# Four more raw buffers for the value chunks, constant rows by DMA, and look-up steps moved into the heads of an attention and any-precision FFN layer

## The chip, the cores and the metric

One Trainium2 chip, all 8 cores, each with the same program on its own data and no exchange between them. The metric is the device time of the slowest core, in microseconds; the number for a kernel is the median of its runs. The engines are TensorE (PE, with its weight loads PEld), VectorE (DVE), ScalarE (ACT), GpSimd (POOL) and SyncE (SP), which here only issues DMAs.

## The reference

Input x is 4 x 512 tokens x 1024. The layer is pre-norm:

```python
x = x + attention(layernorm(x))      # 32 heads of 32, causal softmax, biases, output projection
x = x + ffn(layernorm(x))            # one linear layer with looked-up weights
# attention
q, k, v = h @ Wq.T + bq, h @ Wk.T + bk, h @ Wv.T + bv
att = softmax(where(causal, q @ k.T / sqrt(32), -inf)); out = (att @ v) @ Wo.T + bo
# ffn: weight (o, i) is entry lut[o, code], the code packed as bit planes in qweight
w_l = dequant_kbit(qweight, lut4, 4); w_h = dequant_kbit(qweight, lut8, 8)
y = where(norm(h) > 64, h @ w_h.T, h @ w_l.T) + bias
```

For a token whose norm does not exceed 64 only the 4-bit weights count. The 8-bit path is behind a branch at the end.

## The kernel before

A core has one batch and half of its queries: all 512 tokens (4 tiles of 128) go through the key and value projections, 256 of them (2 tiles) through the rest. All products keep float32 precision with three matmuls: each operand is split into a high part in TensorE's rounded float32 and a low part, and hi x hi, hi x lo and lo x hi are added in PSUM.

**Weight chunks.** The attention's weights come in chunks of 128 x 1024 float32 (512 KB): 0 and 1 are query and key weights of head group 0 (4 heads), 2 to 9 the value weights, 10 to 23 query and key weights of groups 1 to 7 in turn, 24 to 31 the output weights; 32 to 39 are the FFN's own. A chunk is loaded by SyncE into `w_raw` (two buffers, `load_w`, L405), ScalarE copies it into `w_hi` (`split_hi`, L623, three buffers), and VectorE or GpSimd subtracts to get `w_lo` (`split_lo`, L377; `by_vector` says which engine). A load waits for the low part of the chunk two before it; a split waits until the chunk three before it is used (`w_used`).

**Order of the work.** Every engine has its order written out by hand.

1. Layer norm of x and its transposes; projections of Q and K of group 0 (L1093).
2. Values (`value_step`, L1190): eight chunks, each 24 matmuls of 512 columns, accumulated in all eight PSUM banks. When they are complete ScalarE copies the banks into `values` (L685) in the order `EVACUATE`: q_ps, k_ps, the two of score_ps, the two of st_ps, pv_ps, tr_ps. The Q projection of group 1 waits for the first copy, K for the second, the scores of head 0 for the fourth.
3. Q of group 1, scores of head 0, K of group 1, half of Q of group 2.
4. 32 heads in slots s = 0 to 31. In slot s TensorE makes the scores of head s + 1 (L1111 to L1114), turns the row maximum of head s (L1155), runs half a chunk of a later group's projection (until slot 22), attends for a pair of heads (L1142), turns blocks of FFN weights or of attention output, and makes the turned scores of head s (L1125). VectorE takes the row maxima (`maximum`, L801 and L802), GpSimd negates and splits them (L541, L543), ScalarE copies them into the stack (L696) and exponentiates (L726). From slot 26 on, early output projection.
5. Slots 32 to 36 and behind them: output projection (L1229), residual, second layer norm, FFN product, store.

**The stack.** A head's scores come from one product over 100 rows: 96 rows of query and key parts, and 4 constant or maximum rows (`ROW_MASK` to `ROWS`). Per group, 12 DMAs (L421) spread `qk_parts` over the heads of `stack_of[g % 2]`. The constant rows are loaded once into `probs[0]` (L448) and copied by ScalarE into both stacks (L673) ahead of the splits of chunks 6 and 9.

**The look-up.** The FFN's weights are made in 8 tiles of 128 outputs, 12 VectorE steps each (96 in all, counted from 0; step 12 o + k is step k of tile o): 0 spreads a bit plane into masks (L829), 1 makes `low_bit` (L838), 2 to 4 are spreads, 5 to 11 selects (`copy_predicated`, L816). The selects choose among 8 leaves, each lut + low_bit x difference. Leaf j of a tile may run once `LEAF_AFTER[j]` steps of the tile are done; ScalarE makes the even ones (L649), GpSimd the odd ones (L528), and VectorE leaves 4 to 7 of tile 2 (L821). Steps 5 and 6 want leaves 0 to 3, step 8 leaves 4 and 5, step 9 leaves 6 and 7. `leaves_of_chunk` puts the leaves of tiles 0 to 2 behind the splits of certain chunks, `leaves_of_slot` those of the other tiles into the slots: in slot s the leaves whose step was reached in slot s - 1.

VectorE calls `look_up(until)`: 27 steps are done by the low part of chunk 11. Then, before the change, it does

```python
look_up(DQ_BEFORE - 1)     # 33 steps done
qk_lo_part(1, Q)
maximum(0)
look_up(DQ_BEFORE)         # 34
qk_lo_part(1, K)
split_lo(dve, SLOT_CHUNK - 1)
for s in range(SLOTS):     # maximum(s + 1), one step, work of the heads, steps up to dq_until(s)
```

with `dq_until(s) = DQ_BEFORE + DQ_FOUR_SLOTS * (s + 1) // 4`, at most 96: seven steps in four slots, 39 steps done with slot 2, 74 with slot 22, 90 with slot 31, the rest in slots 32 to 35.

Of the kernel before, what the change touches and what calls it, by code (L numbers as in the profile page):

```python
# [46 lines left out]
RING = 3  # L47
RAW_RING = 2

V_CHUNK, QK_CHUNK = 2, KT  # L50
WO_CHUNK = QK_CHUNK + 2 * GROUPS
F_CHUNK = WO_CHUNK + KT
CHUNKS = F_CHUNK + KT
RAW_LAST = F_CHUNK - 3

STEPS = 3 * KT
# [12 lines left out]
DQ_FIRST = 3  # L69
DQ_BEFORE = DQ_FIRST * DQ_OPS - 2  # L70
LOOKS_BEFORE_LOW = 6
DQ_FOUR_SLOTS = 7
LEAF_AFTER = [2, 2, 2, 2, 6, 7, 8, 9]
# [37 lines left out]
def leaves_of_chunk(n):  # L111

    first = {3: (0, 0, 4), 5: (0, 4, 8), 7: (1, 0, 4), 8: (1, 4, 8), 10: (2, 0, 4)}
    o, lo, hi = first.get(n, (0, 0, 0))
    return [(o, j) for j in range(lo, hi)]
# [60 lines left out]
def build(nc, x, w_chunks, bias_cols, rows, bo, fbias, qweight, lut4, lut8, out):  # L176
    with ExitStack() as es:
        def sb(name, shape, dt=F32):
            return es.enter_context(nc.sbuf_tensor(name, shape, dt))
# [33 lines left out]
        inv_sum = sb("inv_sum", [P, OWN, 2])  # L213
        att = [sb(f"att{i}", [P, OWN, P]) for i in range(2)]
        attT_hi = sb("attT_hi", [P, GROUPS, QN], F32R)
        attT_lo = sb("attT_lo", [P, GROUPS, QN], F32R)


        ffn_w = sb("ffn_w", [P, OTILES, KT, P])
        x_in = [ffn_w[:, OTILES - TILES + t].rearrange("p k i -> p (k i)") for t in range(TILES)]  # L220
# [59 lines left out]
        lut_loaded = sem("lut_loaded")  # L280
        rows_loaded = sem("rows_loaded")
        rows_set = sem("rows_set")
        late_loaded = sem("late_loaded")
        words_loaded = [sem(f"words_loaded{i}") for i in range(2)]
        w_loaded = [sem(f"w_loaded{i}") for i in range(RAW_RING)]
        w_last_loaded = [sem(f"w_last_loaded{i}") for i in range(F_CHUNK - RAW_LAST)]
# [73 lines left out]
        def raw_chunk(n):  # L360

            if n < RAW_LAST:
                return w_raw[n % RAW_RING][:, :]
            return late[:, (4 + n - RAW_LAST) * D:(5 + n - RAW_LAST) * D]
# [35 lines left out]
        def _(sp):  # L400
            def load_w(n):
                if n >= RAW_RING:

                    wait_low(sp, n - RAW_RING)
                sp.dma_start(w_raw[n % RAW_RING][:, :], w_chunks[n]).then_inc(w_loaded[n % RAW_RING], 16)  # L405

# [40 lines left out]
            load_x(3)  # L447
            sp.dma_start(probs[0][0:ROWS - ROW_MASK, :], rows).then_inc(rows_loaded, 16)  # L448
            sp.wait_ge(x_loaded[2], 16)
# [3 lines left out]
            load_words(1)  # L453
            for n in range(2, 6):
                load_w(n)
            stack(0)
            load_w(6)
            load_words(2)
            for n in range(7, QK_CHUNK + 2):
                load_w(n)  # L460
            load_words(3)
            for n in range(QK_CHUNK + 2, QK_CHUNK + 5):
                load_w(n)
            load_words(4)
# [43 lines left out]
        def _(pool):  # L508
# [46 lines left out]
            pool.iota(shifts[:, 2, :], pattern=[[1, 32]], base=0, channel_multiplier=0).then_inc(tables_done, 1)  # L555
            pool.iota(ones, pattern=[[0, 32]], base=1, channel_multiplier=0).then_inc(tables_done, 1)
            for t in range(TILES):
                if t == OWN:

                    pool.wait_ge(xn_done, OWN)  # L560
                    split_lo(pool, 0)
                pool.wait_ge(stats_done, t + 1)
                rstd(ln_mv[:, t:t + 1, 1], [ln_rs[:, i, t:t + 1] for i in range(4)])
# [49 lines left out]
        def _(act):  # L613
            def split_hi(n):
# [3 lines left out]
                if n < F_CHUNK:  # L618
                    if n < RAW_LAST:
                        act.wait_ge(w_loaded[n % RAW_RING], (n // RAW_RING + 1) * 16)  # L620
                    else:
                        act.wait_ge(w_last_loaded[n - RAW_LAST], 16)
# [46 lines left out]
            for n in range(3, QK_CHUNK + 4):  # L669
                if n in (6, 9):  # L670

                    act.wait_ge(rows_loaded, 16)
                    act.activation(stack_of[n % 2][ROW_MASK:ROWS, :, :],  # L673
                                   probs[0][0:ROWS - ROW_MASK, :].unsqueeze(1)
                                   .to_broadcast([ROWS - ROW_MASK, GH, QN + SEQ]), ACT.Copy).then_inc(rows_set, 1)
                split_hi(n)
                for o, j in leaves_of_chunk(n):
                    if leaf_engine(o, j) == BY_SCALAR:
                        leaf(o, j)

            act.wait_ge(w_used, V_CHUNK + KT)
            for b in EVACUATE:
                tile, half = divmod(b, 2)
                heads = slice(half * HEADS // 2, (half + 1) * HEADS // 2)
                act.activation(values[:, tile, heads, 0:HD], banks[b].rearrange("p (h d) -> p h d", d=HD),  # L685
                               ACT.Copy).then_inc(v_copied, 1)
# [379 lines left out]
        def _(pe):  # L1066
# [29 lines left out]
            def scores(s):  # L1096
# [4 lines left out]
                if s == 0:  # L1101
                    pe.wait_ge(rows_set, 2)
                    pe.wait_ge(consts, 8)

                    pe.wait_ge(v_copied, 4)
                else:

                    pe.wait_ge(max_done, s)
# [281 lines left out]
```

## Time and profile before

| what | us |
|---|---|
| median of 3 runs | 324.35 |
| lowest and highest | 322.66, 324.83 |
| the profiled execution | 322.99 |
| its span, slowest of 8 cores | 321.1 (316.5 to 321.1) |
| TensorE, VectorE, ScalarE, GpSimd busy | 269.7, 230.9, 165.0, 140.6 |

The profile is one execution on its slowest core. Times in the rows count from the start of the span. A bracket at the end of a row gives how long the engine sat idle ahead of it and what released it. "Clock" is TensorE's granted clock over a stretch, as a share of the full one of 2.4 GHz. Busy matmuls overlap, so the distance of starts, not the duration, is the pace.

### The profile page before, as it was taken

How to read it: one execution, taken by the hardware profiler on the slowest of the kernel's cores; microseconds unless marked ns; L12 is line 12 of the kernel's file. 1: busy time of each engine (PE TensorE's matmuls, PEld its weight loads, DVE VectorE, ACT ScalarE, POOL GpSimd, SP SyncE). 2: the span in 40 equal slices, each digit the busy share in tenths (PEclk: the TensorE clock that was granted, in tenths of full speed). 3: DMA queues.
4: the chain of work that ended last, by engine and by line, in shares of the span. 5: the costliest groups of instructions: out<-in, count | busy, mean ns of one | idle time of the engine just before them, and what ended most of it. 6: DMA issues, size and time to landing. Idle time of an engine off the chain costs nothing.

```text
span 321.1 us, 4437 instructions; the slowest of 8 cores (316.5 to 321.1 us)
## 1 busy us (share of the span) xinstructions
PE 269.7 (84%) x1593; PEld 211.6 (66%) x1593; DVE 230.9 (72%) x301; ACT 165.0 (51%) x217; POOL 140.6 (44%) x167
## 2 busy tenths in 40 slices
PE   0589999995978999999898998977688796959992
PEld 0578887873867777876677777754466564737871
DVE  3665979956997479876859679967857379396441
ACT  1533673374715587646846858287425671243510
POOL 3563552523326529354566545635647140147000
PEclk9999999998699999999999999998969797787997
DMA  6913463413225437055162551706890000000012
GB/s 196 223 66 133 139 162 117 140 22 109 76 65 134 144 84 196 10 123 166 28 162 91 131 158 45 200 37 147 264 301 27 0 0 2 0 0 0 2 58 80
DMA packets 16386, 32.42 MB, mean 101 GB/s; under 512 B 7652, under 2 KB 7652, under 8 KB 16360
## 3 DMA queue, kind: packets, MB, share of 16 engines
q1 hardware_dynamic: 16360, 32.08, 35.3%
q8 instruction: 15, 0.25, 0.3%
q14 instruction: 11, 0.09, 0.1%
HBM read 21.59 MB, written 1.05 MB: 70 GB/s over the span
## 4 chain that ended last, share of the span: by engine, by line
PE 25%; DVE 13%; POOL 10%; issue 7%; ACT 7%; SPq 4%; DMA 3%; DVEq 0%; POOLq 0%; ACTq 0%
PE score_ps L1229 6%; SPq L421 4%; PE pv_ps L1142 4%; PE k_ps L1093 4%; POOL look L528 3%; POOL max_cols L541 3%; DMA w_raw<-w_chunks 3%; DVE w_lo L377 2%; POOL w_lo L377 2%; PE q_ps L1229 2%; DVE look L816 2%; PE q_ps L1093 2%; DVE row_max L802 2%; PE k_ps L1229 2%; POOL max_cols L543 1%
## 5 line engine op out<-in xcount | busy, mean ns | idle before, releaser
L528 POOL TENSOR_SCALAR look<-low_bit,lut_diff,lut 128x1024 f32<-128x1024 f32 x30 | 49.1, 1642 | 52.8 <-DVE look L816 28.8
L541 POOL TENSOR_SCALAR max_cols<-row_max 128x2 fp32r<-128x2 f32 x32 | 28.2, 880 | 62.6 <-DVE row_max L802 62.6
L816 DVE COPY_PREDICATED look<-masks,look 128x1024 int32<-128x1024 uint16 x32 | 45.0, 1406 | 12.8 <-POOL look L528 9.5
L623 ACT ACTIVATE w_hi<-w_raw 128x1024 fp32r<-128x1024 f32 x29 | 30.6, 1057 | 24.1 <-DMA w_raw<-w_chunks 20.0
L816 DVE COPY_PREDICATED ffn_w<-masks,look 128x1024 int32<-128x1024 uint16 x24 | 38.0, 1581 | 0.6
L726 ACT ACTIVATE probs<-st_ps 128x768 f32<-128x768 f32 x32 | 26.0, 811 | 11.6 <-PE st_ps L1128 11.3
L649 ACT ACTIVATE look<-low_bit,lut,lut_diff 128x1024 f32<-128x1024 f32 x22 | 27.2, 1238 | 8.3 <-DVE ffn_w L816 8.0
L1093 PE MATMUL k_ps<-xT_hi,w_hi 128*128 128x512 f32 (+1 forms) x72 | 28.4, 395 | 1.3 <-POOL w_lo L377 1.3
L829 DVE TENSOR_TENSOR masks<-words,places 128x1024 uint16<-128x1024 uint16 x32 | 28.4, 903 | 0.1
L1142 PE MATMUL pv_ps<-probs,values 128*33 128x256 f32 (+1 forms) x256 | 27.3, 362 | 1.1 <-ACT probs L726 1.1
L377 POOL TENSOR_TENSOR w_lo<-w_raw,w_hi 128x1024 fp32r<-128x1024 f32 x10 | 24.8, 2481 | 7.3 <-ACT w_hi L623 5.4
L377 DVE TENSOR_TENSOR w_lo<-w_raw,w_hi 128x1024 fp32r<-128x1024 f32 x19 | 23.7, 1246 | 5.8 <-ACT w_hi L623 5.8
L1093 PE MATMUL q_ps<-xT_hi,w_hi 128*128 128x256 f32 x64 | 21.9, 343 | 7.0 <-ACT values L685 4.5
L801 DVE TENSOR_REDUCE row_max<-score_ps 128x1 f32<-128x256 f32 x32 | 13.4, 419 | 19.5 <-PE score_ps L1114 19.5
L1093 PE MATMUL k_ps<-xT_hi,w_lo 128*128 128x512 f32 (+1 forms) x72 | 26.6, 370 | 0.0
L1093 PE MATMUL k_ps<-xT_lo,w_hi 128*128 128x512 f32 (+1 forms) x72 | 26.6, 369 | 0.0
L696 ACT ACTIVATE stack<-tr_ps 4x256 fp32r<-4x256 f32 x32 | 12.1, 377 | 25.8 <-PE tr_ps L1155 25.6
L1142 PEld LDWEIGHTS pv_ps<-probs,values 128*33 128x33 f32 x256 | 14.7, 121 | 12.4 <-issue 4.6
L1155 PE MATMUL tr_ps<-identr,max_cols 128*100 128x128 f32 x64 | 12.5, 279 | 12.0 <-POOL max_cols L543 4.1
L802 DVE TENSOR_REDUCE row_max<-score_ps 128x1 f32<-128x512 f32 x32 | 21.8, 682 | 0.0
L1125 PE MATMUL st_ps<-stack 100*128 100x128 f32 (+1 forms) x128 | 21.5, 292 | 0.0
L1093 PE MATMUL q_ps<-xT_lo,w_hi 128*128 128x256 f32 x64 | 20.0, 312 | 0.0
(196 smaller groups left out, 676.1 us busy)
## 6 DMA issues: line engine op xcount, KB each, us to landing
w_raw<-w_chunks SPq DMA_DIRECT2D x29, 512.0 KB, 4.0
stack<-qk_parts SPq DMA_DIRECT2D x96, 96.0 KB, 2.1
ffn_w<-x SPq DMA_DIRECT2D x4, 512.0 KB, 4.6
late<-w_chunks SPq DMA_DIRECT2D x3, 512.0 KB, 12.3
late<-x SPq DMA_DIRECT2D x2, 512.0 KB, 4.2
out<-values SPq DMA_DIRECT2D x4, 256.0 KB, 3.1
words<-qweight SPq DMA_DIRECT2D x8, 64.0 KB, 3.0
late<-bo SPq DMA_DIRECT2D x1, 512.0 KB, 5.7
```

Of the source, the lines that this page charges most:

```text
L377: eng.tensor_tensor(lo, raw, hi, ALU.subtract).then_inc(w_lo_done[by_vector(n)], 1)
L528: pool.tensor_scalar(look_buffer(o, LEAF_TO[j]).bitcast(F32), low_bit[:, :], lut_diff[:, o, j:j + 1], lut[:, o, 2 * j:2 * j + 1], ALU.mult ...
L541: pool.tensor_scalar(hi, row_max[par][:, :], -1.0, None, ALU.mult).then_inc(neg_max_hi, 1)
L623: act.activation(w_hi[n % RING][:, :], raw_chunk(n), ACT.Copy).then_inc(w_hi_done, 1)
L649: act.activation(look_buffer(o, LEAF_TO[j]).bitcast(F32), low_bit[:, :], ACT.Identity, bias=lut[:, o, 2 * j:2 * j + 1], scale=lut_diff[:, ...
L726: act.activation(probs[s % PROBS][:, :], st_ps[:, 0:6 * P], ACT.Exp, scale=SCALE)\
L802: dve.tensor_reduce(row_max[par][:, 1:2], score_ps[:, 512:1024], AXIS.X, ALU.max).then_inc(max_done, 1)
L816: dve.copy_predicated(dst, masks[plane][:, :], src).then_inc(dq_done, 1)
L829: dve.tensor_tensor(masks[plane][:, :].rearrange("p (s h) -> p s h", s=SPAN), halves.unsqueeze(1).to_broadcast([P, SPAN, D // SPAN]), plac ...
L1093: return pe.matmul(proj_bank(n % 2)[:, t0:t1], w[:, kt * P:(kt + 1) * P], xt[:, kt, t0:t1], start=start, stop=(i == STEPS - 1 and t1 == (Q ...
L1142: mm = pe.matmul(pv_ps[rows, q0:QN], values[:, tile, 2 * pair + place, :], probs[(2 * pair + place) % PROBS][:, at:at + QN - q0], start=(i ...
L1229: mm = pe.matmul(banks[OUT_BANKS[2 * t + half]], a[:, kt, tokens], w[:, half * 512:(half + 1) * 512], start=(kt == 0 and part == 0), stop= ...
```

## The change

- Value chunks get four raw buffers of their own (`V_RAWS`), laid over the memory of `attT_hi` and `attT_lo`, which is written only later; `raw_home` and `raw_uses` give a chunk's buffer and how often it was used before.
- SyncE's order of issues follows: chunks 2 to 5, then 10 and 11, then 6, then the stack of group 0, and so on.
- The constant rows go straight from memory into both stacks, by two DMAs issued by GpSimd behind its first constants. SyncE's load of them and ScalarE's two copies go.
- Leaves 4 to 7 of tile 1 come behind the split of chunk 9, not 8; leaves 0 to 3 of tile 2 behind chunk 11, not 10, and ScalarE's two of these stand between its fourth and fifth copy of the values.
- `DQ_BEFORE` becomes 30 and `DQ_FOUR_SLOTS` 8: 29 steps before the maximum of head 0, one behind it, then two in each slot: 36 done with slot 2, 76 with slot 22, 94 with slot 31, 96 with slot 32.

```diff
+V_RAWS = 4
+def raw_home(n):
+    return RAW_RING + (n - V_CHUNK) % V_RAWS if V_CHUNK <= n < V_CHUNK + KT else n % RAW_RING
+def raw_uses(n):
+    return sum(raw_home(i) == raw_home(n) for i in range(n))
...
-DQ_BEFORE = DQ_FIRST * DQ_OPS - 2
+DQ_BEFORE = DQ_FIRST * DQ_OPS - 6
...
-DQ_FOUR_SLOTS = 7
+DQ_FOUR_SLOTS = 8
...
-    first = {3: (0, 0, 4), 5: (0, 4, 8), 7: (1, 0, 4), 8: (1, 4, 8), 10: (2, 0, 4)}
+    first = {3: (0, 0, 4), 5: (0, 4, 8), 7: (1, 0, 4), 9: (1, 4, 8), 11: (2, 0, 4)}
...
+        early = nc.alloc_sbuf_tensor_at("early", [P, V_RAWS, D], F32, offset=att_base)
...
-                if n >= RAW_RING:
-                    wait_low(sp, n - RAW_RING)
-                sp.dma_start(w_raw[n % RAW_RING][:, :], w_chunks[n]).then_inc(w_loaded[n % RAW_RING], 16)
+                if raw_uses(n):
+                    wait_low(sp, max(i for i in range(n) if raw_home(i) == raw_home(n)))
+                sp.dma_start(raw_chunk(n), w_chunks[n]).then_inc(w_loaded[raw_home(n)], 16)
...
-            sp.dma_start(probs[0][0:ROWS - ROW_MASK, :], rows).then_inc(rows_loaded, 16)
...
-            for n in range(2, 6):
+            for n in range(V_CHUNK, V_CHUNK + V_RAWS):
                 load_w(n)
+            for n in range(V_CHUNK + KT, V_CHUNK + KT + RAW_RING):
+                load_w(n)
+            load_w(V_CHUNK + V_RAWS)
             stack(0)
-            load_w(6)
             load_words(2)
-            for n in range(7, QK_CHUNK + 2):
+            for n in range(V_CHUNK + V_RAWS + 1, V_CHUNK + 2 * V_RAWS):
                 load_w(n)
             load_words(3)
-            for n in range(QK_CHUNK + 2, QK_CHUNK + 5):
-                load_w(n)
+            load_w(QK_CHUNK + 4)
...
+            for i in range(2):
+                pool.dma_start(stack_of[i][ROW_MASK:ROWS, :, :],
+                               rows.unsqueeze(1).to_broadcast([ROWS - ROW_MASK, GH, QN + SEQ])).then_inc(rows_set, 16)
...
-                if n in (6, 9):
-                    act.wait_ge(rows_loaded, 16)
-                    act.activation(stack_of[n % 2][ROW_MASK:ROWS, :, :],
-                                   probs[0][0:ROWS - ROW_MASK, :].unsqueeze(1)
-                                   .to_broadcast([ROWS - ROW_MASK, GH, QN + SEQ]), ACT.Copy).then_inc(rows_set, 1)
                 split_hi(n)
                 for o, j in leaves_of_chunk(n):
-                    if leaf_engine(o, j) == BY_SCALAR:
+                    if leaf_engine(o, j) == BY_SCALAR and n < QK_CHUNK + 3:
                         leaf(o, j)
             act.wait_ge(w_used, V_CHUNK + KT)
             for b in EVACUATE:
+                if b == EVACUATE[TILES]:
+                    for o, j in leaves_of_chunk(QK_CHUNK + 3):
+                        if leaf_engine(o, j) == BY_SCALAR:
+                            leaf(o, j)
...
-                    pe.wait_ge(rows_set, 2)
+                    pe.wait_ge(rows_set, 2 * 16)
```

## Rows read from the trace of the kernel before

**Rows 1.** The page's busy time of each engine, and one of its groups.

```profile
PE 269.7 (84%) x1593; PEld 211.6 (66%) x1593; DVE 230.9 (72%) x301; ACT 165.0 (51%) x217; POOL 140.6 (44%) x167
...
L528 POOL TENSOR_SCALAR look<-low_bit,lut_diff,lut 128x1024 f32<-128x1024 f32 x30 | 49.1, 1642 | 52.8 <-DVE look L816 28.8
```

**Rows 2.** Stretches: length; busy PE, PEld, DVE, ACT, POOL (count); clock; DMA share, GB/s.

```profile
31.66:77.65 45.99, 45.50 (x194) 35.68 (x192) 37.98 (x34) 24.44 (x19) 17.42 (x8) 1.00 0.38 109
...
77.65:82.16 4.51, 0.00 (x1) 0.03 (x1) 1.72 (x3) 3.94 (x5) 2.74 (x2) 0.84 0.37 118
...
82.16:95.69 13.53, 13.12 (x65) 11.55 (x65) 13.29 (x14) 7.07 (x11) 3.95 (x2) 0.80 0.31 84
...
95.69:111.67 15.98, 14.32 (x103) 11.49 (x102) 10.68 (x16) 7.62 (x13) 10.42 (x11) 1.00 0.50 139
...
111.67:212.34 100.67, 94.34 (x701) 74.70 (x700) 79.76 (x114) 64.17 (x92) 55.69 (x57) 1.00 0.43 114
...
212.34:254.57 42.23, 31.23 (x214) 22.15 (x212) 30.38 (x46) 25.50 (x39) 22.06 (x24) 0.88 0.50 141
...
254.57:277.54 22.97, 20.05 (x83) 14.29 (x84) 15.40 (x16) 8.79 (x10) 3.29 (x2) 0.85 0.00 1
```

**Rows 3.** TensorE in order of time: start, us, instruction, [idle before, releaser].

```profile
71.78 0.74 PE L1190 MATMUL score_ps<-w_hi,xT_hi 128*128 128x512 f32 x2 [0.47 <-DVE w_lo L377]
...
82.16 0.55 PE L1093 MATMUL q_ps<-xT_hi,w_hi 128*128 128x256 f32 x1 [4.51 <-ACT values L685]
...
87.20 0.41 PE L1093 MATMUL q_ps<-xT_hi,w_lo 128*128 128x256 f32 x1
...
94.19 0.36 PE L1093 MATMUL q_ps<-xT_hi,w_hi 128*128 128x256 f32 x1 [0.41 <-DVE qk_parts L791]
...
95.56 0.28 PE L1093 MATMUL q_ps<-xT_hi,w_lo 128*128 128x256 f32 x1
```

**Rows 4.** ScalarE in order of time, 66 to 82 us.

```profile
66.61 2.77 ACT L673 ACTIVATE stack<-probs 4x3072 fp32r<-4x3072 f32 x1
...
78.22 1.24 ACT L649 ACTIVATE ffn_w<-low_bit,lut,lut_diff 128x1024 f32<-128x1024 f32 x1 [6.80 <-DVE low_bit L838]
...
80.50 1.04 ACT L623 ACTIVATE w_hi<-w_raw 128x1024 fp32r<-128x1024 f32 x1
...
81.44 0.57 ACT L685 ACTIVATE values<-q_ps 128x512 f32<-128x512 f32 x1
```

**Rows 5.** SyncE's DMA issues, the stack copies of group 0.

```profile
36.50 7.61 SPq L421 DMA_DIRECT2D stack<-qk_parts  x12
```

**Rows 6.** GpSimd in order of time, two of its instructions.

```profile
7.58 0.23 POOL L518 TENSOR_SCALAR ln_rs<-ln_mv 128x1 f32<-128x1 f32 x1 [5.37 <-DVE ln_mv L777]
...
86.45 3.33 POOL L377 TENSOR_TENSOR w_lo<-w_raw,w_hi 128x1024 fp32r<-128x1024 f32 x1 [5.42 <-ACT w_hi L623]
```

**Rows 7.** VectorE in order of time, 85 to 99 us.

```profile
85.51 0.81 DVE L821 TENSOR_SCALAR look<-low_bit,lut_diff,lut 128x1024 f32<-128x1024 f32 x1
...
87.58 2.74 DVE L821 TENSOR_SCALAR look<-low_bit,lut_diff,lut 128x1024 f32<-128x1024 f32 x1
...
92.36 1.32 DVE L816 COPY_PREDICATED look<-masks,look 128x1024 int32<-128x1024 uint16 x1
...
98.77 0.42 DVE L801 TENSOR_REDUCE row_max<-score_ps 128x1 f32<-128x256 f32 x1
```

**Rows 8.** VectorE's groups of instructions, 95 to 260 us.

```profile
L816 DVE COPY_PREDICATED look<-masks,look 128x1024 int32<-128x1024 uint16 x19 | 27.5, 1449 | 7.9 <-POOL look L528 4.9 <-ACT look L649 2.5 <-issue 0.2
...
L829 DVE TENSOR_TENSOR masks<-words,places 128x1024 uint16<-128x1024 uint16 x20 | 18.7, 945 | 0.1
```

**Rows 9.** TensorE in the last output chunks.

```profile
266.44 0.47 PE L1229 MATMUL score_ps<-w_hi,attT_hi 128*128 128x512 f32 x1 [0.81 <-DVE w_lo L377]
...
271.41 0.48 PE L1229 MATMUL score_ps<-w_hi,attT_hi 128*128 128x512 f32 x1 [1.91 <-DVE w_lo L377]
```

**Rows 10.** VectorE beside them.

```profile
267.46 2.69 DVE L816 COPY_PREDICATED look<-masks,look 128x1024 int32<-128x1024 uint16 x2 [1.17 <-POOL look L528]
```

More of the change, by code:

```diff
@@ L214, in build @@
         att = [sb(f"att{i}", [P, OWN, P]) for i in range(2)]
+        att_base = (nc.sbuf_base + 31) // 32 * 32
         attT_hi = sb("attT_hi", [P, GROUPS, QN], F32R)
+        early = nc.alloc_sbuf_tensor_at("early", [P, V_RAWS, D], F32, offset=att_base)
         attT_lo = sb("attT_lo", [P, GROUPS, QN], F32R)
+        raws = [w[:, :] for w in w_raw] + [early[:, i] for i in range(V_RAWS)]
         ffn_w = sb("ffn_w", [P, OTILES, KT, P])
@@ L280, in build @@
         lut_loaded = sem("lut_loaded")
-        rows_loaded = sem("rows_loaded")
         rows_set = sem("rows_set")
@@ L284, in build @@
         words_loaded = [sem(f"words_loaded{i}") for i in range(2)]
-        w_loaded = [sem(f"w_loaded{i}") for i in range(RAW_RING)]
+        w_loaded = [sem(f"w_loaded{i}") for i in range(RAW_RING + V_RAWS)]
         w_last_loaded = [sem(f"w_last_loaded{i}") for i in range(F_CHUNK - RAW_LAST)]
@@ L362, in raw_chunk @@
             if n < RAW_LAST:
-                return w_raw[n % RAW_RING][:, :]
+                return raws[raw_home(n)]
             return late[:, (4 + n - RAW_LAST) * D:(5 + n - RAW_LAST) * D]
@@ L619, in split_hi @@
                     if n < RAW_LAST:
-                        act.wait_ge(w_loaded[n % RAW_RING], (n // RAW_RING + 1) * 16)
+                        act.wait_ge(w_loaded[raw_home(n)], (raw_uses(n) + 1) * 16)
                     else:
```

## The prediction

> **What bounds the kernel now.** Read first the page's table of busy time [rows 1]: TensorE is busy for 84% of the span and VectorE for 72%, so neither is the bound everywhere and the stages have to be taken one by one. The table of stretches [rows 2] does that. It is cut where the value projection begins and ends (31.66, 77.65), where the next matmul starts (82.16), and at the scores of heads 1, 4, 24 and after the last exponential (95.69, 111.67, 212.34, 254.57). Four things are to be seen. In the 4.51 us from 77.65 to 82.16 TensorE does nothing. In the next 13.53 us it is busy, at a granted clock of 0.80. From 111.67 to 212.34 (slots 3 to 22) it is busy for 94.34 of 100.67 us, and VectorE for 79.76: the projections set the pace and VectorE has 20.9 us to spare. From 212.34 to 254.57 (slots 23 to 31, no projection left) TensorE falls to 31.23 of 42.23 us, and VectorE, at 30.38, stands on the way from scores to maximum to softmax.
>
> The idle 4.51 us has one cause. The matmul at 82.16 is put down to ScalarE's copy of q_ps [rows 3]. ScalarE made that copy at 81.44 although the values were complete at 77.65, since its order has two leaves of tile 2 (78.22, which waited 6.80 us for VectorE's low bit) and the split of chunk 11 (80.50) ahead of it [rows 4]. The 24 matmuls of the Q projection then run from 82.16 to 87.20, which is 0.219 us each; the twelve from 94.19 to 95.56, same size, take 0.125 us [rows 3]. Nearly two to one: the first group ran at 1.2 GHz behind the idle stretch, which is what pulls the granted clock down to 0.80, the second at 2.4.
>
> **The change, part by part.**
>
> *Up to the heads.* (a) The two copies of constant rows leave ScalarE. The second, 2.77 us at 66.61 [rows 4], stood ahead of the split of chunk 9, for whose low part TensorE waited 0.47 us at 71.78 [rows 3]. So the values end at 77.2. The raw rings and the leaves moved from chunk 8 to 9 only take away waits of ScalarE; TensorE is gapless there otherwise, so I give them nothing more. On SyncE's queue the loads of chunks 2 to 5, each of which waited for a low part, now leave together, chunks 10, 11 and 6 follow, and the 12 stack copies of group 0, begun at 36.50 [rows 5], come behind the K low part instead. What they are moved past is early by tens of us, and the last x tile is issued ahead of them: cost 0. The rows' two new DMAs are on GpSimd ahead of a wait of 5.37 us for the first statistics [rows 6], and nobody reads the rows before the first scores. No row shows a DMA issued there. By the nearest, a stack copy at 7.61/12 = 0.63 us of SyncE [rows 5], it is 1.3 us for both; the other end is 0, or more than 5.37 with the statistics late by the excess. I take 0, the wait covers it. (b) With chunk 11 split before the end of the values, and the leaves of tile 2 behind the fourth copy, ScalarE's first copy starts at 77.3 and takes 0.57 [rows 4]; TensorE followed it by 0.15 us before, so it starts at 78.1 instead of 82.16. (c) An idle time of 0.9 us is left, after 45 us of dense work whose granted clock is 1.00 in spite of the 0.47 us at 71.78 [rows 2, 3]; the 4.51 us were too much. I take the full clock: 24 x 0.125 = 3.0 instead of 24 x 0.219 = 5.3, a gain of 2.3 (0 if the clock falls all the same). (d) Scores of head 0 and the K projection took from 87.6 to 94.19 less a wait of 0.41: 6.2 us, unchanged. So K ends at 78.1 + 3.0 + 6.2 = 87.3. (e) What is late next is chunk 12: ScalarE needs eight copies (4.0), two leaves (2.4) and the split (1.05) from 77.3, to 84.8; GpSimd's subtraction takes up to 3.33 [rows 6], to 88.1. So a wait of 0.8, then twelve matmuls (1.5), and the scores of head 1 at 89.6 instead of 95.69: 6.1 us earlier. (f) VectorE did 33 steps before the maximum of head 0 and now does 29. The steps taken out are selects of 1.32 us with a leaf of 0.81 ahead, or 2.74 in one case [rows 7]. The maximum of head 1 came at 98.77, 2.4 us after its scores; now the K low part (89.2) and the low part of chunk 13 (90.4) are over when the scores end. That shortens slot 0 by about 1.0. Gain up to slot 3: 7.1 us; bounds 3.7 (clock low, VectorE late) and 8.5 (no wait for chunk 12).
>
> *Slots 0 to 2.* Before, steps 34 to 38: one select with leaf, one without, three light ones, 5.5 us. Now 30 to 35: four of 0.81 + 1.32 = 2.1 and two of 1.32, 11.2 us, where VectorE had 5.3 of 15.98 us to spare [rows 2]. VectorE then goes: maximum of head 1 until 91.4, two steps to 95.6, maximum of head 2 until 96.7, two steps to 100.9, maximum of head 3 until 102.0. TensorE wants it for the scores of head 4 at 111.67 - 7.1 = 104.6. Cost 0 with 2.6 us to spare, up to 5.7 if all the addition shows.
>
> The four leaves cost 0.81 us [rows 7], but the one at 87.58 took 2.74 while GpSimd's subtraction of 86.45 took 3.33 [rows 6, 7]. Four such collisions would cost 4 x 1.93 = 7.7 us, 5.1 of them beyond the slack. The Trainium skill (page "SBUF — State Buffer", section "Who interferes with whom") says that VectorE, in an operation that uses both its ports, and GpSimd exclude each other for a whole instruction, and that whoever came first decides; the 2.74 us agrees with that. By that rule the sum would lose these 5.1 us wherever GpSimd begins first. I take 0, since in slots 0 and 1 GpSimd has only two small operations of the maximum and, later, one subtraction.
>
> *Slots 3 to 22.* Steps 39 to 73 become 36 to 75: five more, all spreads or low bits, 0.945 us at the mean of their group [rows 8], 4.7 us. VectorE's 20.9 us of idle time takes them in, unless they lie just ahead of a maximum. With two steps in each slot a tile's leaf 7 is now due one slot after the step that uses it, so VectorE waits for GpSimd once per tile (1.64 us at GpSimd's mean [rows 1]); VectorE's select already waits for GpSimd (4.9 us in the heads [rows 8]), so only about 1 us is new. I take a cost of 1.5, from 0 to 5.7.
>
> *Slots 23 to 31.* Steps 74 to 89 become 76 to 93: four more selects (1.45 each [rows 8]) less two light steps (0.945): 3.9 us more on an engine that is on the path here. I take 3.3, from 0 to 5.3 with a longer wait for leaf 7.
>
> *Behind the heads.* Six steps were left, now two. VectorE's selects (such as the pair at 267.46, behind a wait of 1.17 for GpSimd [rows 10]) stand between the low parts of the last chunks, for which TensorE waits 0.81 and 1.91 us [rows 9], and behind the second wait it drops to its lower clock (0.85 over the stretch [rows 2]). Without them the low parts follow ScalarE's splits. What is late next is the low part of chunk 27: the last two steps come right ahead of it and make it 0.6 us later. Gain 0.8 + 1.9 + about 1.5 of clock - 0.6 = 3.6; bounds 1 and 4.8.
>
> Sum: -7.1 + 0 + 1.5 + 3.3 - 3.6 = -5.9 us. The profiled execution took 322.99 us (span 321.1 and 1.9 around it), 1.36 below the median of 324.35, so it becomes 317.1, and a median of 318.4.
>
> **The rivals.**
> 1. *TensorE paces all heads.* Its 94% in slots 3 to 22 speaks for it, its 74% in slots 23 to 31 against. The costs of 1.5 and 3.3 vanish: -7.1 - 3.6 = -10.7, 313.7 us.
> 2. *The step behind the values does not do all it says*: the first copy is early, but the clock falls in the short gap. For it speaks the wait of 1.91 at 271.41, after which matmuls slow down; against it, that this stretch was full of holes and the value projection has none. -5.9 + 2.3 = -3.6, 320.7 us.
> 3. *VectorE's leaves meet GpSimd in slots 0 to 2* (the 2.74 us row). -5.9 + 5.1 = -0.8, 323.5 us. The page of the Trainium skill named above has its rule.
> 4. *Slower: VectorE becomes the pace of every slot.* Place: the selects that now stand between one maximum and the next. Price: 5.7 + 4.7 + 3.9 = 14.3 us moved into slots 0 to 31, against 10.7 gained outside them. It decides once more than 75% of the moved time shows. All of it gives +3.6, 327.9 us. For it: VectorE is at 79% in slots 3 to 22. Against: its 20.9 us of idle time there.
>
> **How the numbers follow.** Chances: forecast 0.44, rival 1 0.22, rival 2 0.13, rival 3 0.13, rival 4 0.08. A measurement of this kernel can tell about 1% (3.2 us) from no change. The forecast's own range is 315.3 to 321.2, so nine tenths of it count as faster (0.40); with rival 1 whole and 0.09 of rivals 2 and 3, faster has 0.71. Same gets what is left of the forecast and most of rivals 2 and 3, 0.20; slower gets rival 4 and a rest, 0.09. The range of 312.5 to 324.0 holds forecast, rivals 2 and 3 and most of rival 1; left out are rival 4 and the bounds taken together.
>
> **What would show it.** Right: values end near 77.2, the first q_ps matmul within 1 us of it and at 0.12 us apiece; scores of head 1 near 89.6 and of head 4 near 104.6; slots 23 to 31 some 3 us longer; the last output chunks without a wait for a low part above 0.5 us. Wrong: a granted clock near 0.5 behind the values; leaves of over 2 us on VectorE in slots 0 to 2; TensorE waiting for GpSimd's maxima for more than a few us in slots 3 to 22; a select that still stands ahead of chunk 28's low part.

## The result and the profile after

The changed kernel took 322.23 us (median; 320.72 to 325.74), the kernel before 324.56 beside it (322.16 to 329.72): a ratio of 0.9939, 95% interval 0.9914 to 0.9965. Ratios, and means over executions further down, leave out the executions in the chip's slower state (one of the changed kernel's 18), so this is not the quotient of the two medians. So it is faster, by 0.6% where 1.8% was forecast, and the likeliest case was the wrong one: 0.6% lies inside the 1% that the prediction counted as "same". The profiled execution's slowest core spans 321.1 us, as before.

The table of stretches of the kernel after has the columns of [rows 2]. It is cut where the values begin and end (33.33, 78.50), at the scores of heads 0, 1, 4 and 24 (82.23, 89.86, 105.60, 216.41) and at 256.00 and 277.00; the last exponential ends 1.6 us behind the first of these two, so the last two rows do not match [rows 2] exactly.

```profile
33.33:78.50 45.17, 45.17 (x194) 35.72 (x192) 38.71 (x35) 19.72 (x18) 18.43 (x9) 1.00 0.24 67
78.50:82.23 3.73, 2.95 (x25) 2.94 (x25) 3.57 (x4) 3.65 (x6) 3.73 (x2) 1.00 0.29 114
82.23:89.86 7.63, 7.63 (x43) 6.23 (x41) 3.24 (x5) 6.32 (x9) 4.82 (x4) 1.00 0.40 98
89.86:105.60 15.74, 14.16 (x102) 11.42 (x101) 15.58 (x17) 8.10 (x13) 7.50 (x6) 1.00 0.61 167
105.60:216.41 110.81, 100.67 (x706) 80.32 (x704) 84.53 (x122) 66.58 (x97) 57.39 (x61) 0.94 0.39 103
216.41:256.00 39.59, 30.16 (x205) 21.95 (x204) 29.88 (x44) 24.12 (x36) 21.53 (x23) 0.87 0.48 150
256.00:277.00 21.00, 17.52 (x92) 13.17 (x91) 12.55 (x15) 8.12 (x10) 3.28 (x3) 1.00 0.00 1
```

TensorE of the kernel after in order of time, around the end of the values and in the last output chunks:

```profile
78.15 0.39 PE L1206 MATMUL tr_ps<-w_hi,xT_lo 128*128 128x512 f32 x1
79.32 0.36 PE L1109 MATMUL q_ps<-xT_hi,w_hi 128*128 128x256 f32 x1 [0.78 <-ACT values L701]
...
82.12 0.28 PE L1109 MATMUL q_ps<-xT_hi,w_lo 128*128 128x256 f32 x1
...
89.86 0.28 PE L1127 MATMUL score_ps<-stack 98*128 98x256 f32 x1
...
266.86 0.47 PE L1245 MATMUL score_ps<-w_hi,attT_hi 128*128 128x512 f32 x1 [0.72 <-DVE w_lo L390]
```

Up to the heads the change does what was worked out: 0.78 us idle instead of 4.51, then 24 matmuls 0.12 us apart where [rows 3] had 0.219, the clock at 1.00. In the last output chunks one wait of 0.72 us is left of the 0.81 and 1.91 in [rows 9], and the clock is 1.00. But two things went the other way. The values, 45.17 us against 45.99, start at 33.33 instead of 31.66. And the stretch from head 4 to head 24 takes 110.81 us instead of 100.67: TensorE idles 10.1 us there (6.3 before) and is busy for 100.67 us (94.34 before) with the same work, at a clock of 0.94 where it had 1.00.

One core is one sample, so each stage below is the difference of medians over the 8 cores of the profiled execution (times of the scores of heads 1, 4, 24 and 31, and the span's end). The runs' names are those of the experiments.

```
run                head 1  head 4  4 to 24  24 to 31  31 to end  span   ratio, 95% interval
before               94.9   110.9    100.5      32.3       75.7  319.4
after                89.6   105.3    108.1      33.8       71.4  318.6   0.9939 (0.9914-0.9965)
a_again              89.5   105.2    108.2      33.8       71.0  318.2   0.9922 (0.9900-0.9945)
e1_rows_late         87.6   103.3    108.5      32.7       71.4  315.9   0.9897 (0.9863-0.9931)
e2_odd               89.5   105.4    105.1      31.9       70.0  312.4   0.9822 (0.9771-0.9873)
e4_old_steps         95.4   110.7     99.1      32.3       75.7  317.8   0.9988 (0.9960-1.0015)
e5_loads_first       89.2   104.9    106.3      32.8       71.6  315.6   0.9902 (0.9866-0.9938)
e6_leaf7             89.1   104.9    107.7      33.2       71.3  317.1   0.9904 (0.9878-0.9929)
e8_steps_only        93.8   109.6    108.6      33.5       71.3  323.0   1.0080 (1.0053-1.0107)
e7_late_odd_first    87.4   103.8    103.4      31.2       70.2  308.6   0.9622 (0.9588-0.9657)
f1_late_odd          87.5   103.4    105.8      32.1       69.8  311.0   0.9750 (0.9696-0.9804)
f2_odd_first         89.1   105.0    103.2      31.3       70.2  309.6   0.9664 (0.9615-0.9714)
f3_late_first_old    93.0   108.7     98.8      31.1       75.0  313.6   0.9859 (0.9807-0.9911)
```

The change's account, by this table: -5.6 us up to head 4, +7.6 in slots 3 to 22, +1.5 in slots 23 to 30, -4.3 behind the scores of head 31: -0.8 us in all. The changed kernel itself in another execution, a_again, comes within 0.4 us of the row "after" in every column.

### The profile page after: what moved, and what is told of

Read it like the earlier page. It is cut to its first block, busy times and chain, and to the rows that moved or that the text cites. A ratio compares the mean times of both kernels' runs of the same rounds, so it can differ in the third digit from the quotient of the medians.

```text
span 321.1 us, 4436 instructions; the slowest of 8 cores (314.4 to 321.1 us)
## 1 busy us (share of the span) xinstructions
PE 268.9 (84%) x1593; PEld 213.1 (66%) x1593; DVE 230.2 (72%) x301; ACT 160.0 (50%) x215; POOL 144.3 (45%) x169
## 4 chain that ended last, share of the span: by engine, by line
PE 48%; DVE 15%; POOL 13%; issue 8%; ACT 7%; DMA 5%; SPq 2%; DVEq 0%; POOLq 0%; ACTq 0%
PE k_ps L1109 9%; PE score_ps L1245 6%; PE score_ps L1206 4%; PE st_ps L1206 3%; PE q_ps L1109 3%; POOL max_cols L554 3%; PE pv_ps L1158 3%; DMA ffn_w<-x 3%; DVE look L832 3%; PE q_ps L1245 2%; DVE ffn_w L832 2%; SPq L434 2%; POOL look L541 2%; DVE row_max L818 2%; POOL w_lo L390 2%
## 5 line engine op out<-in xcount | busy, mean ns | idle before, releaser
L554 POOL TENSOR_SCALAR max_cols<-row_max 128x2 fp32r<-128x2 f32 x32 | 29.6, 926 | 73.3 <-DVE row_max L818 73.0
L640 ACT ACTIVATE w_hi<-w_raw 128x1024 fp32r<-128x1024 f32 x21 | 22.2, 1058 | 25.6 <-DMA w_raw<-w_chunks 19.2
L1109 PE MATMUL k_ps<-xT_hi,w_hi 128*128 128x512 f32 (+1 forms) x72 | 29.4, 408 | 1.3 <-POOL w_lo L390 1.3
L1158 PE MATMUL pv_ps<-probs,values 128*33 128x256 f32 (+1 forms) x256 | 25.4, 343 | 2.8 <-ACT probs L742 2.8
L1109 PE MATMUL k_ps<-xT_lo,w_hi 128*128 128x512 f32 (+1 forms) x72 | 27.4, 381 | 0.0
L845 DVE TENSOR_TENSOR masks<-words,places 128x1024 uint16<-128x1024 uint16 x32 | 27.0, 858 | 0.0
L1158 PEld LDWEIGHTS pv_ps<-probs,values 128*33 128x33 f32 x256 | 13.9, 115 | 13.4 <-issue 3.4
L1141 PE MATMUL st_ps<-stack 100*128 100x128 f32 (+1 forms) x128 | 22.8, 303 | 0.0
L1109 PE MATMUL q_ps<-xT_hi,w_lo 128*128 128x256 f32 x64 | 19.6, 307 | 0.0
```

The costliest lines, as they stand in the source:

```text
L554: pool.tensor_scalar(hi, row_max[par][:, :], -1.0, None, ALU.mult).then_inc(neg_max_hi, 1)
L845: dve.tensor_tensor(masks[plane][:, :].rearrange("p (s h) -> p s h", s=SPAN), halves.unsqueeze(1).to_broadcast([P, SPAN, D // SPAN]), plac ...
L1109: return pe.matmul(proj_bank(n % 2)[:, t0:t1], w[:, kt * P:(kt + 1) * P], xt[:, kt, t0:t1], start=start, stop=(i == STEPS - 1 and t1 == (Q ...
L1141: pe.matmul(st_ps[:, at:at + QN - q0], ks[:, tile * P:(tile + 1) * P], qs[:, q0:QN], start=(at % 512 == 0), stop=False)
L1158: mm = pe.matmul(pv_ps[rows, q0:QN], values[:, tile, 2 * pair + place, :], probs[(2 * pair + place) % PROBS][:, at:at + QN - q0], start=(i ...
```

## The experiments

### Where the start was lost: e1_rows_late

The two DMAs of the constant rows go behind GpSimd's memsets, to 26.68 us of core 4's trace instead of 2.21; nothing else changes.

```diff
             pool.iota(ones, ...)
-            for i in range(2):
-                pool.dma_start(stack_of[i][ROW_MASK:ROWS, :, :], ...).then_inc(rows_set, 16)
...
             (memsets of max_cols)
+            for i in range(2):
+                pool.dma_start(stack_of[i][ROW_MASK:ROWS, :, :], ...).then_inc(rows_set, 16)
```

> The changed kernel, with GpSimd's two DMAs of the constant rows moved behind its constants for the maxima (about 29 us in) instead of about 2 us in; nothing else. Theory A: those early DMAs share the DMA engines with x and make x's second tile land about 2 us late, which shifts all that follows: third x load at about 7.3 us again instead of 9.8, the values begin about 1.5 us earlier, the time falls by 1.3 to 2 us, to about 0.989 of the kernel before. Rival B: the late x tile is chance or bandwidth shared by the cores: no difference beyond 0.3%, 0.994.

Measured 0.9897, 320.28 us, as theory A had it. The start of the kernel after, core 4: GpSimd, SyncE and TensorE in order of time.

```profile
2.21 1.38 POOL L572 DMA_DIRECT2D stack<-rows  x2
...
9.81 0.33 SPq L449 DMA_DIRECT2D ffn_w<-x  x1
...
11.43 0.67 POOL L531 TENSOR_SCALAR ln_rs<-ln_mv 128x1 f32<-128x1 f32 x1 [2.04 <-DVE ln_mv L793]
...
18.13 0.58 PE L1109 MATMUL q_ps<-xT_hi,w_hi 128*128 128x256 f32 x1 [1.41 <-DVE xT_lo L802]
```

The same of e1_rows_late, core 4:

```profile
6.69 0.33 SPq L449 DMA_DIRECT2D ffn_w<-x  x1
...
8.31 0.67 POOL L531 TENSOR_SCALAR ln_rs<-ln_mv 128x1 f32<-128x1 f32 x1 [0.62 <-DVE ln_mv L793]
...
15.01 0.58 PE L1109 MATMUL q_ps<-xT_hi,w_hi 128*128 128x256 f32 x1 [1.41 <-DVE xT_lo L802]
```

Issuing both DMAs costs GpSimd 1.38 us, the bound of 1.3 that the prediction took from SyncE's rows, and the wait for the first statistics does cover it. What is late is x: SyncE issues the third tile when the second has landed, at 9.81 instead of 6.69. Over the 8 cores the median of the first Q matmul is 15.8 us before, 17.9 after, 15.9 with the rows late; the scores of head 1 follow by the same 2.0 us. That the rows' transfers take x's place in the DMA engines is the likely reason. In the first 14 us of the profiled cores these engines are busy for 79% of the time and move 2.29 MB in the kernel after, 64% and 2.68 MB before, 67% and 2.63 MB with the rows late. That fits, but only the delay is shown.

### Is it the steps? e4_old_steps and e8_steps_only

e4 is the changed kernel with the old counts of steps, e8 the kernel before with the new ones.

```diff
-DQ_BEFORE = DQ_FIRST * DQ_OPS - 6      # e4: as before the change
+DQ_BEFORE = DQ_FIRST * DQ_OPS - 2
-DQ_FOUR_SLOTS = 8
+DQ_FOUR_SLOTS = 7
```

> The changed kernel with the look-up steps as before (DQ_BEFORE 34, seven in four slots): only the raw buffers, the rows by DMA and the moved leaves are left of the change. Theory A (the moved steps cost the heads what they gain ahead of them): the scores of head 1 come about 3 us later than in the changed kernel, the heads take about 4 us less from there to the scores of head 31, the tail 4 us more; ratio 0.990 to 0.996. Theory B (rounds of the projections pace the heads, steps do not matter): the heads from the scores of head 4 on take as long as in the changed kernel, within 1.5 us, and the time is 2 to 4 us above it, ratio 1.000 to 1.006.

> The kernel before with only DQ_BEFORE 30 and eight steps in four slots; raw buffers, rows and leaves as before. The old steps with the rest of the change gave 0.9988. Theory A (both parts are needed ahead of the heads: TensorE's idle time behind the values goes with the leaves, VectorE's lateness with the steps, and each hides the other): scores of head 1 at most 2 us earlier than before, heads 8 to 10 us longer, tail 4 us shorter: slower, ratio 1.005 to 1.015. Rival D (the steps alone bring the gain ahead of the heads): scores of head 1 about 5 us earlier, ratio 0.995 to 1.002.

Neither half is worth anything: e4 0.9988 (its interval holds 1, and neither theory's range holds 0.9988), e8 1.0080 (slower, as theory A said), both together 0.993. In e4 the values are copied early as in the kernel after, but head 1 comes at 95.4 us, later than before the change. TensorE and VectorE of e4, core 4:

```profile
81.51 0.36 PE L1109 MATMUL q_ps<-xT_hi,w_hi 128*128 128x256 f32 x1 [0.78 <-ACT values L701]
95.25 0.55 PE L1109 MATMUL q_ps<-xT_hi,w_hi 128*128 128x256 f32 x1 [4.53 <-DVE qk_parts L807]
```

```profile
93.45 1.28 DVE L832 COPY_PREDICATED look<-masks,look 128x1024 int32<-128x1024 uint16 x1
94.63 0.47 DVE L807 SCALAR_TENSOR_TENSOR qk_parts<-q_ps,bias,qk_parts 128x256 fp32r<-128x256 f32 x1
```

The 4.51 us of idle time were not removed but moved: with the old 33 steps ahead of Q's low part, VectorE comes to it at 94.63, and TensorE waits 4.53 us for it. Only with fewer steps there does the early copy of the values pay; and in e8, with fewer steps but without the early copy, TensorE still idles 4.53 us behind the values, VectorE waits 3.52 and 3.88 us for ScalarE's copies of Q and K (core 4), and head 1 comes 1.1 us earlier instead of 5.3. The price is in the other column: 99.1 us from head 4 to 24 with the old steps, 108.1 and 108.6 with the new ones, whichever kernel they are in (100.5 before). So the +7.6 us belong to the two steps a slot, and so do the 4 us gained behind head 31.

### How two steps a slot cost 8 us: e6_leaf7, e5_loads_first, e2_odd

Two of the waits in the kernel after, core 4. SyncE, ScalarE, TensorE, VectorE and GpSimd in order of time:

```profile
134.67 8.16 SPq L434 DMA_DIRECT2D stack<-qk_parts  x12
142.87 1.07 SPq L418 DMA_DIRECT2D w_raw<-w_chunks  x2
...
149.14 1.06 ACT L640 ACTIVATE w_hi<-w_raw 128x1024 fp32r<-128x1024 f32 x1 [3.86 <-DMA w_raw<-w_chunks]
...
151.06 0.60 ACT L673 ACTIVATE ffn_w<-tr_ps 128x512 f32<-128x512 f32 x1
...
151.71 0.39 PE L1171 MATMUL tr_ps<-identr,max_cols 128*100 128x128 f32 x2 [1.63 <-ACT ffn_w L673]
...
152.46 0.28 PE L1109 MATMUL q_ps<-xT_lo,w_hi 128*128 128x256 f32 x1
152.57 0.28 PE L1109 MATMUL q_ps<-xT_hi,w_lo 128*128 128x256 f32 x1
...
154.76 0.41 PE L1109 MATMUL q_ps<-xT_hi,w_lo 128*128 128x256 f32 x1
154.97 0.41 PE L1109 MATMUL q_ps<-xT_hi,w_hi 128*128 128x256 f32 x1
...
164.60 2.39 POOL L390 TENSOR_TENSOR w_lo<-w_raw,w_hi 128x1024 fp32r<-128x1024 f32 x1
166.99 1.19 POOL L541 TENSOR_SCALAR look<-low_bit,lut_diff,lut 128x1024 f32<-128x1024 f32 x1
...
168.27 1.32 DVE L832 COPY_PREDICATED look<-masks,look 128x1024 int32<-128x1024 uint16 x1 [3.55 <-POOL look L541]
169.48 0.41 DVE L817 TENSOR_REDUCE row_max<-score_ps 128x1 f32<-128x256 f32 x1
...
171.87 1.23 POOL L556 TENSOR_TENSOR max_cols<-row_max,max_cols 128x2 fp32r<-128x2 f32 x1
...
173.24 0.36 PE L1171 MATMUL tr_ps<-identr,max_cols 128*100 128x128 f32 x2 [1.68 <-POOL max_cols L556]
```

First chain, at 151.71: the load of an odd chunk stands behind 12 stack copies (8.2 us) in SyncE's queue, ScalarE waits 3.86 us for it, and its copy of turned FFN weights, which TensorE needs, stands behind that split. Second chain, at 173.24: GpSimd has a subtraction ahead of the odd leaf, a select of VectorE waits 3.55 us for the leaf, a row maximum stands behind the select, and TensorE waits 1.68 us for its columns.

Both chains were there before the change, with TensorE hardly waiting for them. ScalarE, VectorE and TensorE of the kernel before, core 0:

```profile
150.51 1.06 ACT L623 ACTIVATE w_hi<-w_raw 128x1024 fp32r<-128x1024 f32 x1 [2.14 <-DMA w_raw<-w_chunks]
...
168.19 1.32 DVE L816 COPY_PREDICATED look<-masks,look 128x1024 int32<-128x1024 uint16 x1 [3.49 <-POOL look L528]
...
173.19 0.36 PE L1155 MATMUL tr_ps<-identr,max_cols 128*100 128x128 f32 x2 [0.84 <-POOL max_cols L543]
```

So the select's wait of 3.5 us is not what the change added; TensorE's wait behind it is. At the first place, the columns of head 12, TensorE waits for nothing on any core before, and 1.0 to 1.6 us on four of the eight cores after. At the second, the columns of head 16, it waits 0.8 us on seven cores and 1.3 on one before, and 1.7 to 1.9 on all eight after.

Behind the wait at 151.71 matmuls of 256 columns first start 0.11 us apart and, from about 154, 0.21: the lower of TensorE's two clocks. So a wait of 1.6 us can be paid again as slower matmuls: of the 10.1 us that this core lost between head 4 and head 24, 3.8 are idle time and 6.3 busy time. The kernel before has no wait of TensorE above 0.84 us from head 9 to head 17 on core 0, and there the clock is 1.00.

e6_leaf7 takes the subtraction away from in front of the leaf: GpSimd runs leaf 7 in the slot in which step 8 is done.

```diff
-    return [(o, j) for o in range(DQ_FIRST, OTILES) for j in range(LEAVES)
+    return [(o, j) for o in range(DQ_FIRST, OTILES) for j in range(LEAVES - 1)
...
+def last_leaves_of_slot(s):
+    return [(o, LEAVES - 1) for o in range(DQ_FIRST, OTILES)
+            if dq_until(s - 1) < o * DQ_OPS + LEAF_AFTER[LEAVES - 1] <= dq_until(s)]
...
+                for o, j in last_leaves_of_slot(s):      # GpSimd, ahead of the slot's low part
+                    leaf(o, j)
```

> The changed kernel; GpSimd runs leaf 7 of a tile in the slot in which its step 8 is done, behind the negation for the next head and ahead of the subtraction of a weight chunk, instead of at the start of the next slot. Step counts stay even. Theory A (what the odd count took away was the wait for leaf 7 behind GpSimd's other work): VectorE's wait for GpSimd in the heads falls from 14.1 us to about 7, the heads shorten by 3 to 5 us as with the odd count, ratio 0.980 to 0.987. Rival C (the odd count helped by where the steps of tile 2 and the spreads fall, the wait itself lies beside other work): wait shorter, time within 1 us of the changed kernel.

e5_loads_first takes SyncE's round out of the first chain:

```diff
+                after_stack = s and any(m == K for _, m in qk_parts_of_slot(s - 1))
-                if s % 2 == 0 and n < WO_CHUNK + RING:
+                if s % 2 == 0 and n < WO_CHUNK + RING and not after_stack:   # not behind them
                     load_w(n)
...
                 for g in stacks:
+                    if SLOT_CHUNK + 1 + (s + 1) // 2 < WO_CHUNK + RING:
+                        load_w(SLOT_CHUNK + 1 + (s + 1) // 2)     # the next odd chunk, ahead of the 12 copies
                     stack(g)
```

> The changed kernel; on SyncE the load of the next odd weight chunk (17, 19, 21, 23, 25) is issued ahead of the twelve stack copies of its group instead of behind them; nothing else. Theory B (the round through SyncE's queue paces the heads): the load lands about 8 us earlier, the distance of one group's stack copies to the next falls from about 22.2 us by 1 to 3, the time by 4 to 10 us, ratio 0.965 to 0.982. Theory A (VectorE's steps and TensorE's work pace them): the load lands earlier and nothing follows, within 1 us, ratio 0.991 to 0.996.

e2_odd shifts all pairs of steps by one, so that the pairs are 7, 8 and 9, 10 instead of 8, 9: steps 8 and 9 of a tile fall into two slots, and leaf 7 is made between them.

```diff
-DQ_BEFORE = DQ_FIRST * DQ_OPS - 6
+DQ_BEFORE = DQ_FIRST * DQ_OPS - 5
```

> The changed kernel with DQ_BEFORE 31 instead of 30, two steps a slot as there: one step more ahead of the heads, and steps 8 and 9 of a tile no longer in one slot. Theory A (the parity makes VectorE wait for GpSimd's leaf 7 in the middle of a slot): VectorE's wait for GpSimd's leaves in the heads falls from 9.5 us to under 4, and the time by 2 to 4 us, ratio 0.983 to 0.988. Theory B (the heads are paced by the round from a group's K low part over the stack copies, the next weight load, its split and its projection to the next K low part): the wait falls but the time stays within 1 us, ratio 0.993 to 0.997.

e6 came out at 0.9904, not at its theory A's 0.980 to 0.987 and no different from the changed kernel itself run again beside it (a_again, 0.9922).

> The changed kernel itself, beside the three others, for differences of less than one per cent. All theories: ratio 0.991 to 0.997.

GpSimd, VectorE and TensorE of e6, core 4, at the place of the second chain:

```profile
160.03 1.20 POOL L547 TENSOR_SCALAR look<-low_bit,lut_diff,lut 128x1024 f32<-128x1024 f32 x1
161.20 2.37 POOL L396 TENSOR_TENSOR w_lo<-w_raw,w_hi 128x1024 fp32r<-128x1024 f32 x1
...
161.32 3.44 DVE L840 COPY_PREDICATED look<-masks,look 128x1024 int32<-128x1024 uint16 x1 [1.21 <-POOL look L547]
164.67 0.40 DVE L825 TENSOR_REDUCE row_max<-score_ps 128x1 f32<-128x256 f32 x1
...
168.38 0.36 PE L1179 MATMUL tr_ps<-identr,max_cols 128*100 128x128 f32 x2 [1.85 <-POOL max_cols L562]
```

The leaf is early now and the select waits 1.21 us instead of 3.55, but it begins 0.12 us behind GpSimd's subtraction and takes 3.44 us instead of 1.32. Wait and select together are 4.65 us instead of 4.87, and TensorE waits 1.85 us as before. From head 1 to 256 us of core 0 the waits for GpSimd's leaves fall from 9.4 to 4.8 us, and the same 37 selects grow from 55.4 to 60.2 us in sum. The wait for the leaf was thus only one form of the loss; the subtraction of 2.4 us on GpSimd in the midst of VectorE's selects is the other. The Trainium skill (page "SBUF — State Buffer", section "Who interferes with whom") says that a VectorE instruction with two inputs in SBUF contends with a GpSimd instruction that reads SBUF; the 3.44 us agrees with that.

e5 gained 1.8 us from head 4 to 24; its 0.9902 lies above theory B's range and just below theory A's. e2 (0.9822, a little better than theory A's range) gained 3.0 there, 1.9 up to head 31 and 1.4 behind. Each takes away one chain and leaves the other. In e5 TensorE has no wait at the first place on any core, and 1.8 to 1.9 us at the second on all eight. In e2 it waits 0.4 us or less at the second place on all eight, but at the first it still waits for ScalarE's copy on seven, 2.7 us on the slowest. The sum of VectorE's waits does not tell this: on e2's slowest core those for GpSimd's leaves are 3.5 us, as expected, but those for ScalarE's leaves are 9.7, together 13.2 against 9.5 in the kernel after. What stands behind a wait decides.

### Together: e7, f1, f2, f3

e7 has the edits of e1, e2 and e5; f1 those of e1 and e2, f2 those of e2 and e5; f3 is e7 with the old counts of steps.

> The changed kernel with three edits together: rows by DMA late, DQ_BEFORE 31, and the odd weight chunks loaded ahead of the stack copies. If they act in different places they add up: 0.42% + 1.17% + 0.37% below the changed kernel, ratio 0.973 to 0.978. If the late wait and the round through SyncE's queue cover one another, the third adds nothing to the other two: 0.977 to 0.980.

> The changed kernel with the rows' DMAs behind GpSimd's memsets and an odd number of steps ahead of the slots (31), SyncE's order of issues as in the changed kernel. Measured so far, as ratios to the kernel before: rows late alone 0.990, odd count alone 0.982, odd chunks loaded ahead of the stack copies alone 0.990, all three 0.962, the changed kernel 0.993. Theory A (the parts add up, and the three together only gained by chance of one profile): 0.979, slots 4 to 24 near 105 us as with the odd count alone. Theory B (odd count and early loads mend two reasons for the same idle gaps of TensorE, and only both together keep its clock up): also 0.979 here, with the clock of heads 13 to 17 below 1.00 on some cores. Theory C (the early start at the front is what is doubled): 0.965 here, the clock at 1.00 in heads 13 to 17 on all cores.

> The changed kernel with an odd number of steps ahead of the slots (31) and SyncE's load of the next odd chunk ahead of the 12 stack copies; the rows' DMAs stay where the change put them. Theory A (parts add up): 0.979. Theory B (odd count and early loads together keep TensorE's clock up in heads 9 to 24): 0.966 to 0.969, that is all three's 0.962 and the 0.004 to 0.006 of the rows' delay, heads 4 to 24 in 103 us and the clock of heads 13 to 17 at 1.00 on all cores. Theory C (the start is what counts): 0.979, clock dips in heads 13 to 17 on some cores.

> The version with rows late, odd chunks loaded ahead of the stack copies, and the old steps (34 ahead of the slots, seven in four slots): what is left of the change is its raw buffers, its order of loads and its place for the leaves, and the step counts go. If the eight steps in four slots are a loss once the rest is in order, this is the fastest of all, below 0.962, with heads 4 to 24 near 99 us. If the steps pay with the loads in order (the tail gives back 4 us and the slots cost less than that), this stays above 0.962: the old steps alone made 0.9988 out of 0.993, so 0.985 to 0.992 with the start and the loads mended, with heads 4 to 24 near 98 us and a tail from the scores of head 31 to the end near 75 us instead of 70.

e7 took 311.94 us, 0.9622, below both ranges that were expected of it, and is the fastest. f2 came out at 0.9664, inside theory B's 0.966 to 0.969; f1 at 0.9750 against 0.979, its interval holding that; C's 0.965 for f1 lies outside it. TensorE in f2, core 4, at the places of the two chains:

```profile
148.90 0.37 PE L1174 MATMUL tr_ps<-identr,max_cols 128*100 128x128 f32 x2
...
168.68 0.36 PE L1174 MATMUL tr_ps<-identr,max_cols 128*100 128x128 f32 x2 [0.36 <-POOL max_cols L559]
```

And the stretches from head 4 to 24 of f2 and of f3, each on its slowest core, columns as above:

```profile
106.83:210.52 103.69, 96.63 (x705) 76.02 (x704) 86.40 (x121) 66.28 (x97) 58.33 (x60) 0.98 0.41 111
```

```profile
108.71:207.50 98.79, 93.92 (x701) 74.69 (x700) 79.69 (x114) 65.80 (x95) 54.40 (x57) 1.00 0.47 116
```

The two waits of 1.63 and 1.68 us have become none and 0.36, on every core none and 0.3 to 0.4. The clock is 1.00 from head 13 to 17 on all eight cores (0.87 to 0.94 on seven of them in the kernel after), and 103.7 us are left of 110.8. So the two chains are shown as causes of loss between heads 9 and 17, but not all of the loss is mended. By the medians f2 still takes 2.7 us more than the kernel before from head 4 to 24. A wait of 1.7 us for VectorE's normalized output of a head (`att`), which comes with the odd count, stands between heads 9 and 13, where five of the eight cores still show 0.92. And heads 21 to 24 take 18.4 us instead of 16.3, with TensorE idle for 2.4 us there instead of 0.9 at a clock of 1.00; in every run with two steps a slot they take 18 us or more, and no experiment went after that.

One thing of theory B isn't borne out: by the median core the parts do not more than add up. Over the executions on record it spans 318.0 us on average in the kernel after, 312.1 in e2, 315.8 in e5 and 309.8 in f2: 5.9 and 2.2 us alone, 8.2 together. The time gains more because the slowest core sets it, with 320.5, 316.0, 318.6 and 311.7 us: 4.5 and 1.9 alone, 8.8 together. The first chain sets the cores apart there: heads 9 to 13 take 23.0 to 27.0 us from core to core in e2, with waits of up to 2.7 us for ScalarE's copy, and 21.9 to 22.5 in f2.

f3 is slower than e7 by 7.6 us, at 319.49 (0.9859, as its rival expectation said). With the loads in order and the odd count the new steps cost 4.6 us from head 4 to 24 and give 4.9 up to head 4 and 4.8 behind the scores of head 31. So the step counts are the better ones, once TensorE isn't made to wait.

## Why the prediction was wrong in size

1. *Behind the values: right.* The first matmul starts 0.8 us behind the last one of the values ends (0.9 worked out), the 24 are 0.12 us apart, the clock is 1.00; rival 2 (the clock falls) is out. That VectorE's fewer steps and the early copy need each other was in it only as part (f), "about 1.0"; e4 shows that without (f) nothing is gained at all. The upper bound of the gain, 8.5, is not what its terms make: 7.1 and the 0.8 of the wait for chunk 12 are 7.9.
2. *The rows' two new DMAs, "I take 0, the wait covers it": wrong.* The issue is hidden, but they cost 2.0 us (e1) as x's second tile lands late. Both bounds were made from the issuing engine; the transfers beside them were left out. With these 2.0 us the 6.1 worked out for head 1 should have shown as 4.1; the medians show 5.3, so the rest was a little better than worked out.
3. *Slots 0 to 2: right.* Head 1 to head 4 took 15.7 us, 16.0 before. A select did meet GpSimd's subtraction there (3.39 us at 100.44), but not the leaves (0.79 to 0.85 us on all eight cores), and it was hidden: rival 3 fell at this place. Its mechanism came back in slots 3 to 22 as the 3.44 us of e6.
4. *Slots 3 to 22, "I take a cost of 1.5": the step that failed.* It measured +7.6 us. The wait for leaf 7 was in the sum at about 1 us; on the profiled cores VectorE's waits for GpSimd's leaves went from 4.9 to 9.5 us. The premise was that VectorE's 20.9 us of idle time take in 4.7 us of added steps "unless they lie just ahead of a maximum". The amount was not the point: e2, with as many steps in these slots, takes 3.0 us less, so it counts which step stands ahead of which maximum. At head 16 the maximum stands behind a select that waits for GpSimd, and a sum over 100 us says nothing of that. The wait at head 12 runs over SyncE's and ScalarE's order, which the step left out. And the upper bound of 5.7, the 4.7 and the 1 added up, had no term for the clock: 1.00 to 0.94, it made another 6.3 us of busy time from 3.8 us of idle time on the profiled core. Rival 4 had the place right (selects between one maximum and the next) and its 14.3 us too large; the projections' pace (rival 1) did not hide it.
5. *Slots 23 to 31: 1.5 us instead of 3.3*, within its bounds.
6. *Behind the heads: -4.3 us, forecast -3.6: right*, though one wait of 0.72 us for a low part stayed where none above 0.5 was forecast. Every run with the new steps takes 69.8 to 71.6 us there, every run with the old ones 75.0 or 75.7.

Corrected terms: -5.6 up to head 4 (the rows' 2.0 us included), +7.6, +1.5, -4.3 make -0.8 us of the median span, and the measured difference of the times is 2.3. Part of that is the choice of execution: the profiled one was short for the kernel before (322.99 us) and long for the kernel after (322.91). Over the executions on record that list their cores (36 and 17) the median core's span falls by 1.3 us (319.4 to 318.0) and the slowest core's by 1.8 (322.3 to 320.5). The rest is not accounted for.

## What to carry to other kernels

Spare time of an engine over a long stretch hides added work only if no one waits behind it in its order; look slot by slot at what stands between the producer's result and the consumer's wait. A long wait in a trace is no loss by itself: the select's 3.5 us were there before, and only TensorE's wait behind it was new. Where TensorE is close to gapless, price a new wait twice: its length and the slower matmuls that may follow it, from rows of the same trace. A load that is "free" to issue can still delay a transfer on which the start hangs, and two edits that measure as nothing and as a loss (0.9988 and 1.0080 here) may be halves of one gain.

## What the runs showed of the hardware that was not expected

- In the kernel after, GpSimd issues two DMAs of 48 KB at 2.21 us, which takes it 1.38 us. The second tile of x, 512 KB, has landed at 8.3 to 10.1 us on seven of eight cores there, by SyncE's issue of the third right behind it, and at 6.6 to 7.5 before.
- Waits of TensorE of 1.6 to 1.9 us inside heads that keep it busy for over 90% were followed by matmuls at half pace (0.11 to 0.21 us apart), while 0.78 us behind the value projection was not. The length alone does not decide it: in f2 the same wait of 1.7 us between heads 9 and 13 left the clock of that stretch at 1.00 on three cores and at 0.92 on five, and 1.52 us on core 4 of the kernel before left it at 1.00.
- Moving a GpSimd instruction out of VectorE's way by one place turned a wait of 3.55 us into one of 1.21 and a select of 3.44 us instead of 1.32: nearly the same loss under another name.
